# Local-attention layers with feed-forward units: a later slot for two value products, gates ahead of the value product, a bias moved to ScalarE, tables made early

## The edit

The first two odd-value products (p8, p9) stand in later slots, with v8 and v9 behind them. The gates stand ahead of the value product V7. The normalisation's scale is folded into its product with the spread reciprocal deviation, on VectorE, and its bias is added by ScalarE, where the copy c0 and the bias now come ahead of the weights X1. The rotation tables of a layer are made by VectorE into a second tile during the unit before, and ScalarE copies them. The rotation's second product has one buffer instead of two. The semaphores follow.

```diff
-PE_PLAN = """B0 S0 T7' G6' t4' V6' p0 t5' spread'    B1 S1 T0 G7' p1 V7' gate'    B2 S2 G0 p2 V0 T1 t6' p8 value0'    B3 S3 T2 G1 t7' V1 p3 p9 value2'
-             B4 S4 T3 G2 t0 V2 p4 y1    B5 S5 T4 G3 t1 V3 p5 y2' mean    B6 S6 T5 G4 t2 V4 p6 p10 var    B7 S7 T6 G5 t3 V5 p7 p11""".split()
-DVE_PLAN = """max0 inv6' att6' r7' tab    xn' max1 inv7' att7' r0    max2 inv0 att0 r1    g0' g1' max3 inv1 att1 r2
-              g2' max4 inv2 att2 r3    x1 max5 inv3 att3 r4    x2' centre max6 inv4 att4 r5    vareps max7 inv5 att5 r6 diag""".split()
-ACT_PLAN = """X0 e4' c7' q0 e5'    X1 c0 q1 gelu0' gelu1' gelu2'    X2 c1 q2 e6' v8    X3 c2 e7' q3 v9
-              X4 c3 e0 q4    X5 shift c4 e1 q5    X6 dsq c5 e2 q6 v10    X7 c6 e3 q7 v11 xs""".split()
+PE_PLAN = """B0 S0 T7' G6' t4' V6' p0 t5' spread'    B1 S1 T0 G7' p1 gate' V7'    B2 S2 G0 p2 V0 T1 t6' value0'    B3 S3 T2 G1 t7' V1 p3 p8 value2'
+             B4 S4 T3 G2 t0 V2 p4 y1    B5 S5 T4 G3 t1 V3 p5 y2' mean p9    B6 S6 T5 G4 t2 V4 p6 p10 var    B7 S7 T6 G5 t3 V5 p7 p11""".split()
+DVE_PLAN = """max0 inv6' att6' r7'    xn' max1 r0 inv7' att7'    max2 inv0 att0 r1    g0' g1' max3 inv1 att1 r2
+              g2' max4 inv2 att2 r3 tab    x1 max5 inv3 att3 r4    x2' centre max6 inv4 att4 r5    vareps max7 inv5 att5 r6 diag""".split()
+ACT_PLAN = """X0 e4' c7' q0 e5'    tab c0 xn' X1 q1 gelu0' gelu1' gelu2'    X2 c1 q2 e6'    X3 c2 e7' q3 v8
+              X4 c3 e0 q4    X5 shift c4 e1 q5 v9    X6 dsq c5 e2 q6 v10    X7 c6 e3 q7 v11 xs""".split()
 POOL_PLAN = """n7'    n0    n1    n2    n3    n4    n5    root n6""".split()
...
         w.w1, w.w2 = sb("w1", [P, 2 * FFN_IN]), sb("w2", [P, 3, D])
-        w.turn_tab, w.col = sb("turn_tab", [P, 2, 2, QT, DH]), sb("col", [P, 9])
+        w.turn_tab, w.next_tab, w.col = sb("turn_tab", [P, 2, 2, QT, DH]), sb("next_tab", [P, 2, 2, QT, DH]), sb("col", [P, 9])
         w.xs = sb("xs", [P, 2, S])
         w.sq, w.ssq, w.rinv = sb("sq", [P, 2, 512]), sb("ssq", [P, 8, 8]), sb("rinv", [P, 8, 8])
-        w.qk, w.r2 = sb("qk", [P, QK, 512]), sb("r2", [P, 2, 512])
+        w.qk, w.r2 = sb("qk", [P, QK, 512]), sb("r2", [P, 512])
         w.qT, w.kT = sb("qT", [P, 2, ITEMS, S]), sb("kT", [P, 2, ITEMS, EDGE + S])
...
         sem = lambda n: ctx.enter_context(nc.semaphore(f"l1fb_{n}"))
-        w.ready, w.tables = sem("ready"), sem("tables")
+        w.ready, w.tables, w.tables_in = sem("ready"), sem("tables"), sem("tables_in")
         w.qk_in, w.v_in, w.dup_in = [sem(f"qk_in{n}") for n in range(4)], sem("v_in"), sem("dup_in")
...
         each = lambda name, n: [f"{name}{i}" for i in range(n)]
-        w.proj, w.turn = Steps(sem("proj"), [f"p{u}" for u in (0, 1, 2, 8, 3, 9, 4, 5, 6, 10, 7, 11)]), Steps(sem("turn"), each("t", 8))
+        w.proj, w.turn = Steps(sem("proj"), [f"p{u}" for u in (0, 1, 2, 3, 8, 4, 5, 9, 6, 10, 7, 11)]), Steps(sem("turn"), each("t", 8))
...
         w.att_made = lasting(chip, "attended", each("att", ITEMS))
-        w.norm, w.moved = Steps(sem("norm"), ["x1", "diff", "vareps", "diag"]), Steps(sem("moved"), ["x1s", "dsq"])
-        w.made = Steps(sem("made"), ["xn0", "xn", "g0", "g1", "g2", "x2"])
+        w.norm, w.moved = Steps(sem("norm"), ["x1", "diff", "vareps", "diag"]), Steps(sem("moved"), ["x1s", "dsq", "xn"])
+        w.made = Steps(sem("made"), ["xn0", "g0", "g1", "g2", "x2"])
...
         after(eng, w.rot, f"rot{u}", x)
-        nc.gpsimd.tensor_tensor(w.qk[:, u, :], w.qk[:, u, :], w.r2[:, u % 2, :], ALU.add).then_inc(*w.unit_norm.end(f"add{u}"))
+        nc.gpsimd.tensor_tensor(w.qk[:, u, :], w.qk[:, u, :], fp(w.r2), ALU.add).then_inc(*w.unit_norm.end(f"add{u}"))
         after(eng, w.unit_norm, f"add{u}", x)
...
-    def tables(x):
-        if x.b:
-            return
-        after(eng, w.rot, "rot7", x.past(1))
+    def make_tables(layer):
         for k in range(2):
...
                 o = slice(0, DH) if part == 0 else slice(DH // 2 - lo, DH - lo)
-                last = nc.vector.tensor_tensor(w.turn_tab[:, k, part, :, o], f.xpos[:, k, part, :, o],
-                                               f.spread[:, k, x.layer, lo:hi].unsqueeze(1).to_broadcast([P, QT, hi - lo]), ALU.mult)
+                last = nc.vector.tensor_tensor(w.next_tab[:, k, part, :, o], f.xpos[:, k, part, :, o],
+                                               f.spread[:, k, layer, lo:hi].unsqueeze(1).to_broadcast([P, QT, hi - lo]), ALU.mult)
         last.then_inc(w.tables, 1)
-        eng.wait_ge(w.tables, x.layer + 1)
+
+    def tables(x):
+        if x.b == B - 1 and not (x.j is None and x.layer == FFN_LAYERS - 1):
+            make_tables(x.layer + 1)
+
+    make_tables(0)
     def rotate(x, u):
...
         after(eng, w.turn, f"t{u // 2 * 2 + 1}", x.past(1))
-        after(eng, w.unit_norm, f"add{(u - 2) % QK}", x.past(0 if u >= 2 else 1))
-        src, r1, r2 = heads(ps[:, PROJ_BANK(u), :]), heads(w.qk[:, u, :]), heads(w.r2[:, u % 2, :])
+        after(eng, w.unit_norm, f"add{(u - 1) % QK}", x.past(0 if u else 1))
+        if u == 0 and x.b == 0:
+            eng.wait_ge(w.tables_in, x.layer + 1)
+        src, r1, r2 = heads(ps[:, PROJ_BANK(u), :]), heads(w.qk[:, u, :]), heads(fp(w.r2))
         tab = lambda part, o: w.turn_tab[:, k, part, q, o].unsqueeze(1).to_broadcast([P, 8, o.stop - o.start])
...
     def normed(x):
...
         if x.b == 0:
-            nc.vector.tensor_copy(fp(w.col), f.cols[:, :, x.layer])
+            nc.vector.tensor_copy(fp(w.col), f.cols[:, :, x.layer]).then_inc(w.tables, 1)
+            eng.wait_ge(w.tables, x.layer * 2 + 2)
         after(eng, w.feed, "spread", x)
-        nc.vector.tensor_tensor(fp(w.diff), fp(w.diff), fed(chip, "spread"), ALU.mult).then_inc(*w.made.end("xn0"))
-        after(eng, w.made, "xn0", x)
-        nc.vector.tensor_scalar(fp(w.diff), fp(w.diff), w.col[:, 0:1], w.col[:, 1:2], ALU.mult, ALU.add).then_inc(*w.made.end("xn"))
+        nc.vector.scalar_tensor_tensor(fp(w.diff), fed(chip, "spread"), w.col[:, 0:1], fp(w.diff), ALU.mult, ALU.mult).then_inc(*w.made.end("xn0"))
     def gated(x, i):
...
+    def tables(x):
+        if x.b:
+            return
+        eng.wait_ge(w.tables, x.layer * 2 + 1)
+        after(eng, w.rot, "rot7", x.past(1))
+        nc.scalar.activation(w.turn_tab[:, :, :, :, :], w.next_tab[:, :, :, :, :], ACT.Copy).then_inc(w.tables_in, 1)
+
+    def normed(x):
+        after(eng, w.made, "xn0", x)
+        nc.scalar.activation(fp(w.diff), fp(w.diff), ACT.Identity, bias=w.col[:, 1:2]).then_inc(*w.moved.end("xn"))
+
     def moved_on(dst, src):
...
-    l1_ffn_run(eng, ACT_PLAN, {"q": PROJECT, "e": PROJECT, "v": PROJECT, "xs": 2, "shift": FEED, "dsq": FEED, "gelu": FEED},
-               {"q": square, "e": turned, "v": values, "X": weights, "c": kept, "gelu": gelu, "xs": next_input, "shift": residual_moved, "dsq": squares})
+    l1_ffn_run(eng, ACT_PLAN, {"q": PROJECT, "e": PROJECT, "v": PROJECT, "xs": 2, "shift": FEED, "dsq": FEED, "gelu": FEED, "tab": PROJECT, "xn": FEED},
+               {"q": square, "e": turned, "v": values, "X": weights, "c": kept, "gelu": gelu, "xs": next_input, "shift": residual_moved, "dsq": squares,
+                "tab": tables, "xn": normed})
 def l1_ffn_pe(nc, eng, chip, f, w):
...
             eng.wait_ge(w.v_in, x.layer * 16 + 16)
-        if m < 2:
-            after(eng, w.turned, f"e{6 + m}", x.past(1))
-            if m and not x.past(1).real:
-                after(eng, w.vals, "v8", x)
+        if m:
+            after(eng, w.turned, f"e{m}", x)
         else:
-            after(eng, w.turned, f"e{m}", x)
+            after(eng, w.turned, "e7", x.past(1))
         weights = w.wqkv[:, 2 * H * DH:3 * H * DH].rearrange("p (c j d) -> p j c d", j=2, d=DH)
...
-        before = {0: "v9", 3: "v10", 4: "v11"}
+        before = {0: "v8", 2: "v9", 3: "v10", 4: "v11"}
         if n in before:
             after(eng, w.vals, before[n], x)
-        elif n == 6:
-            after(eng, w.turned, "e5", x)
-            after(eng, w.gelu, "gelu2", x.past(2))
-        elif n == 7 and x.past(-1).real:
-            after(eng, w.vals, "v8", x.past(-1))
         else:
             after(eng, w.turned, f"e{n - 1}", x)
+        if n == 6:
+            after(eng, w.gelu, "gelu2", x.past(2))
         for c in range(2):
...
     def gates(x):
         now = x.past(-2)
-        after(eng, w.made, "xn", x)
+        after(eng, w.moved, "xn", x)
         eng.wait_ge(w.w1_in, x.layer * 16 + 16)
...
```

## The computation

```python
def attn_layer(x, Wqkv, qs, ksc, Wo):
    q, k, v = (sh(t) for t in jnp.split(x @ Wqkv, 3, -1))
    q = l2norm(q) * qs
    k = l2norm(k) * ksc
    q = q * cos * scale + rotate_half(q) * sin * scale
    k = k * cos * inv + rotate_half(k) * sin * inv
    out = local_attention(q, k, v)              # softmax over 64 keys
    return out.transpose(0, 2, 1, 3).reshape(b, n, INNER) @ Wo

def ffn_layer(x, g, bln, W1, b1, W2, b2):
    xn = (x - mu) / jnp.sqrt(var + 1e-05) * g + bln
    a, gate = jnp.split(xn @ W1 + b1, 2, -1)
    return a * jax.nn.gelu(gate, approximate=False) @ W2 + b2

for i in range(6):
    x = attn_layer(shift_tokens(x), ...) + x
    x = ffn_layer(shift_tokens(x), ...) + x
```

## Where the time went without the edit

| what | value |
|---|---|
| time, median of 3 | 2673.77 us (2671.05 to 2684.93) |
| profiled execution, its own time | 2681.69 us |
| its span | 2679.9 us |
| granted TensorE clock, mean of the span | 0.908 |
| stretch 850 to 1900 us: TensorE busy | 903.93 of 1050 us, granted clock 0.94 |
| same stretch: VectorE, ScalarE, GpSimd busy | 652.98, 609.83, 695.20 us |
| first and last start of the normalisation (L3439, 24 of them) | 859.7 and 1868.7 us |

### Profiler output for the unedited kernel

One profiled execution on the slowest core, in us unless ns is written; L12 is line 12 of the kernel. 1 busy time (PEld: TensorE's weight loads), 2 busy tenths in 40 slices (PEclk: granted clock), 3 DMA queues, 4 the chain that ended last, 5 costly groups with the idle time before them and its releaser, 6 DMA issues. The chain is left out here.

```text
span 2679.9 us, 62181 instructions
## 1 busy us (share of the span) xinstructions
PE 2296.9 (86%) x24591; PEld 1324.1 (49%) x24643; DVE 1401.7 (52%) x3403; ACT 1146.0 (43%) x2573; POOL 913.6 (34%) x807
## 2 busy tenths in 40 slices
PE   4989998799768988888888989897697996998998
PEld 2445666455424555555455545554356443454443
DVE  3544544466367665766666666664364213573333
ACT  1324452155336565656655665654151111263221
POOL 2010000201168676776676766762101002000000
PEclk7989998889689998999999999999696897798999
DMA  2110000000021111111111111110000010000010
GB/s 60 25 29 1 1 1 1 13 6 3 0 65 34 36 38 32 46 29 47 27 40 47 24 43 36 38 24 16 16 3 16 16 31 10 15 2 25 24 36 20
DMA packets 57695, 65.36 MB, mean 24 GB/s; under 512 B 8957, under 2 KB 37285, under 8 KB 57396
## 3 DMA queue, kind: packets, MB, share of 16 engines
q1 hardware_dynamic: 54900, 58.86, 8.6%
q10 hardware_dynamic: 2496, 2.36, 0.4%
HBM read 33.26 MB, written 0.52 MB: 13 GB/s over the span
## 5 line engine op out<-in xcount | busy, mean ns | idle before, releaser
L3348 POOL TENSOR_TENSOR l1fb_rinv<-l1fb_ssq,neghalf 128x8 f32<-128x8 f32 x192 | 316.1, 1647 | 286.2 <-DVE l1fb_ssq L3389 284.6
L3488 ACT ACTIVATE l1fb_p<-ps,l1fb_shift 128x64 f32<-128x64 f32 x768 | 178.6, 315 | 321.9 <-DVE l1fb_shift L3404 180.8
L3539 PE MATMUL ps<-l1fb_wqkv,l1fb_xs 128*128 128x512 f32 x384 | 218.5, 652 | 39.7 <-DVE l1fb_diff L3439 23.6
L3350 POOL TENSOR_TENSOR l1fb_qk<-l1fb_qk,l1fb_r 128x512 f32<-128x512 f32 x192 | 243.8, 1270 | 0.0
L3352 POOL TENSOR_TENSOR l1fb_qk<-l1fb_qk,l1fb_rinv 128x512 f32<-128x512 f32 x192 | 200.7, 1045 | 15.1
L3554 PE MATMUL ps<-l1fb_wqkv,l1fb_xs 128*64 128x512 f32 x384 | 113.9, 674 | 61.0 <-ACT l1fb_kT L3474 56.6
L3397 DVE TENSOR_TENSOR l1fb_r<-ps,l1fb_turn_tab 128x256 f32<-128x256 f32 x384 | 143.0, 414 | 0.0
L3409 DVE RECIPROCAL l1fb_rden<-ps 128x4 f32<-128x4 f32 x192 | 35.0, 182 | 191.5 <-PE ps L3617 191.2
L3387 DVE TENSOR_REDUCE l1fb_ssq<-l1fb_sq 128x8 f32<-128x512 f32 x192 | 129.9, 676 | 8.5 <-ACT l1fb_sq L3468 8.3
L3394 DVE TENSOR_TENSOR l1fb_qk<-ps,l1fb_turn_tab 128x512 f32<-128x512 f32 x192 | 132.7, 691 | 0.3
L3575 PE MATMUL ps<-ident,l1fb_qk 128*128 128x128 f32 x768 | 120.6, 280 | 12.3 <-POOL l1fb_qk L3352 7.1
(11 more groups left out here) (707 smaller groups left out, 5175.2 us busy)
## 6 DMA issues: line engine op xcount, KB each, us to landing
l1fb_v<-l1fb_v SPq DMA_DIRECT2D x48, 260.0 KB
l1fb_v<-l1fb_v SPq DMA_DIRECT2D x48, 195.0 KB
l1fb_wqkv<-in_L_ffn_Wqkv SPq DMA_DIRECT2D x24, 256.0 KB, 2.7
l3f_w<-in_L_ffn_W SPq DMA_DIRECT2D x21, 256.0 KB, 3.0
l2f_w<-in_L_ffn_W SPq DMA_DIRECT2D x16, 256.0 KB, 3.0
l1fb_wqkv<-in_L_ffn_Wqkv SPq DMA_DIRECT2D x6, 512.0 KB, 4.2
l1fb_wo<-in_L_ffn_Wo SPq DMA_DIRECT2D x6, 512.0 KB, 4.0
l1fb_w<-in_L_ffn_W SPq DMA_DIRECT2D x6, 341.0 KB, 2.9
```

The lines of the kernel that those rows point to most:

```text
L3348: nc.gpsimd.tensor_tensor(w.rinv[:, u, :], w.ssq[:, u, :], chip.neghalf[:, 0:8], ALU.pow).then_inc(*w.unit_norm.end(f"rinv{u}"))
L3350: nc.gpsimd.tensor_tensor(w.qk[:, u, :], w.qk[:, u, :], w.r2[:, u % 2, :], ALU.add).then_inc(*w.unit_norm.end(f"add{u}"))
L3488: last = nc.scalar.activation(w.p[:, c % 2, q, j, :], ps[:, SCORE_BANK + j, q * SEEN:(q + 1) * SEEN], ACT.Exp, bias=w.shift[:, c, j, q:q + 1])
L3539: nc.tensor.matmul(ps[:, PROJ_BANK(u), :], w.xs[:, x.odd, q * P:(q + 1) * P], w.wqkv[:, col:col + 512], start=True, stop=True)\
```

## Measured

New time over old: 0.9676, so faster.

The changed kernel takes 2590.09 us (median of 4 runs, 2588.54 to 2591.29) against 2675.27 us for the kernel before (4 runs): 85.2 us less, a ratio of 0.9676 with a 95% interval of 0.9649 to 0.9703. The profiled execution took 2589.72 us, with a span of 2587.9 us.

What follows compares the result with a forecast made beforehand. TensorE sets the pace, losing time where its program order meets late chains, most at the first odd-value product. Gains of about 48, 18, 7.9 and 8 make 82 us; less 20, 62 stay: 2612 us, between 2580 and 2648.

Steps and rivals of the forecast that it cites:

- About 48 us of that wait go: First odd-value product, all 24 units: its wait for the sixth turned copy falls away, about 48 of 55.5 us.
- The clock gives back 18 us: Products behind the odd product's wait: clock loss (1.97 against 1.08 us) taken as 1.5 us in half the units.
- The gates bring 7.9 us: Third gate product on TensorE: no longer waits for the copy behind the weights, 7.9 us gained.
- The tables and the bias together bring a third of the 23.6 us: Bias leaves VectorE, so maxima and gates come sooner; with early tables, about 8 us of 23.6 us gained.
- 20 us come back at the next turn: ScalarE passes weights, table loads and gelus before the sixth copy, which the next turn awaits: 0.8 us a unit lost.
- The way to end slower, a single rotation buffer: Rotations wait for GpSimd's addition in 192 places, 0.7 us each reaching TensorE: 134 us cost, 2726 us; slower given 0.04.

Runs made afterwards that it cites:

- the two-buffer kernel: Kernel before with first two odd products later, gates first and bias on ScalarE, tables still late, two rotation buffers: 2608.32 us, ratio 0.9724.

## Afterwards

### Why the forecast held, and which of its terms were off

The forecast was 2612 us with a range of 2580 to 2648, from a sum of 82 us gained and 20 given back. The kernel measured 2590.09 us against 2675.27 us: right in direction and inside the range, but 22 us below the likeliest time.

The main cause is the one that the forecast named. The first odd-value product waited up to 2.9 us in each unit for the sixth turned copy, with which ScalarE empties the bank of PSUM, the memory of matmul results, that this product writes, 55.5 us in all, and TensorE's clock fell after the longer waits. With that product moved alone, and nothing else, the kernel took 2621.57 us against 2679.31 us. The stretch from the first to the last normalisation of the feed-forward units shrank from 1009.0 to 953.0 us: 56.0 of the 85.9 us that the whole change takes out of it.

- **About 48 us of that wait go.** It held: the wait of the odd products fell from 55.5 to 8.4 us, though some 12 us came back as waits of up to 0.7 us on the turns and on the products ahead of the scores.
- **The clock gives back 18 us.** For this part it held: with the odd products moved alone TensorE was busy for 18.1 us less. In the unit read, the granted clock was 0.99 in the 2.9 us of idling and 0.55 in the 3.7 us after it, near the lower of the two levels of 1.2 and 2.4 GHz, and 1.00 again after that. The forecast stopped there, and the whole change took off 31.8 us of busy time: 7.9 us more with the gates and the bias, and 5.8 us more with the early tables and the single buffer. The Trainium skill, "TensorE: Matmul & The Clock Gate", section "What's actually happening", says that the clock is throttled by default and that activity releases it; the trace agrees, with 0.55 right behind an idle stretch and 1.00 once matmuls had run again.
- **The gates bring 7.9 us, as the third of them no longer waits for copied weights.** The wait named is gone, but the size came right for another reason. On top of the moved odd product, gates and bias brought 8.8 us, of which 7.9 us were shorter busy time and only 1.0 us were waits, since other waits grew as the old one went, which the forecast had not counted: the projections waited 6.9 us for attended values, the turns 7.6 us more for the gated products (6.9 to 14.5) and the gates 3.1 us more for the bias (2.0 to 5.1). Taken alone, gates and bias brought 35.0 us in the stretch, because they also shortened the odd product's wait, in the unit read to 1.97 us, after which the product ran at full speed (1.08 us).
- **The tables and the bias together bring a third of the 23.6 us that the projections wait for the normalisation, about 8 us. This is the term that was mis-sized.** At five layer starts VectorE's table making (2.95 us in the one read) held up the normalisation, and TensorE's wait for it stands just ahead of a projection. In the one read TensorE stood still for 3.77 us, and the six gate products behind it took 2.90 us, where they take 1.46 us in the changed kernel. With the odd product and the gates changed, making the tables early took 21.1 us out of the stretch (945.4 to 924.3 us, one rotation buffer in both): 16.5 us of idling and 4.6 us of busy time. Put alone into the kernel before, early tables and the single buffer brought only 6.0 us in the stretch and 10.9 us in time (2667.58 us against 2678.52 us), as the odd product's wait and others grew, and of the 21 odd products behind a wait of over 1 us, 17 took over 1.5 us, where it was 10 before.
- **20 us come back at the next turn, which waits for the sixth copy.** The place held, and 14.5 of the 20 us stand there, in 20 waits; with the odd products moved alone it was 6.9 us. The reason did not: in the unit read, the copy was done 0.9 us before the turn started, and the wait ended with the gated products on VectorE, 0.1 us ahead of the turn.
- **The way to end slower, a single rotation buffer.** It did not come: the rotation waited for GpSimd's addition in 7 places of 192, 11.6 us in all, and all seven lie at the start of the block, ahead of the stretch. With late tables, one buffer instead of two cost 1.7 us between the first rotation and the first normalisation and 1.2 us in the stretch. The time of that run was 5 us above that of the two-buffer kernel (2613.38 and 2608.32 us), with intervals that overlap; 3.6 of the 7.0 us between their spans lie ahead of the first rotation, where the kernels are the same. Two buffers beside the early tables were not tried.

Put together in the stretch: the moved odd products brought 56.0 us where the sum has 46 (48 and 18, less 20), gates and bias 8.8 us where it has 7.9, and the tables 21.1 us where it has 8. So the gain came out too small by two terms that both missed the same way: too little for the tables, and too much given back. The parts are not independent: alone they take 56.0, 35.0 and 6.0 us out of the stretch, 97 us in the sum, and together 85.9 us.

### What to carry to other kernels

A wait that several steps feed is where parts of a change meet: price each part on top of the others, since one part alone can look useless (6 us) or too good (35 us). Where TensorE pauses for some 3 us, read the durations of the matmuls behind the pause as well: here over a third of the gain was matmuls that ran faster. A wait that comes once in a layer hides in a total; its longest entry (3.8 us) gives it away, and multiplied by the five layer starts it makes 19 us, near the 21.1 us measured once the odd product was out of the way.

### What the runs showed of the hardware that was not expected

- In the kernel before, a pause of 2.89 us was followed by an odd product of 1.97 us. With only the gates and the bias changed, a pause of 1.98 us left the product at 1.08 us in several units and was followed by 1.98 us in one; with only the tables and the buffer changed, one of 1.80 us was followed by 1.87 us, and one of 2.81 us by 1.08 us. In these kernels the length of the pause alone does not tell whether the clock falls.
- The bias on VectorE (128x256 f32, read from and written to SBUF, the on-chip memory) took between 0.411 and 1.487 us. In the unit read it ran from 1363.54 to 1365.01 us, while GpSimd's addition ran from 1363.59 to 1364.85. The same bias on ScalarE took 0.496 to 0.509 us in all 24 units. The Trainium skill, "Advanced Engine Details and Errata", section "VectorE Performance Modes", says that a second port of VectorE to SBUF is shared with GpSimd, and that GpSimd's instructions and VectorE's two-port ones can block each other. The end just behind the addition agrees; which mode the operation ran in, no run here shows.
